# A dense stage whose products run one step ahead of their residual, with the floor in front of the evacuation on ScalarE and the constant products in the adapter's bank

## The chip, the cores and the metric

The kernel runs on one core of a Trainium2 chip. The metric is the device time of one execution in microseconds (us), as the median of several runs. The profile is one execution, recorded by the hardware; its times count from its first instruction.

## The reference, cut to what matters

4096 tokens of width 256 pass through two layers. Layer 0 adds a feed-forward block of inner width 704 with fake-quantised activations and weights. Layer 1 sends each batch of 512 tokens through an adapter that the batch's language id chooses, normalises, and adds the two best of nine experts for each token.

```python
# layer 0, the end of it: h is quantised to whole steps of one scale
h = act_fake_quant(silu(gate) * up, clip_down)     # clip(round(h / scale), -128, 127) * scale
x = x + einsum('bsi,hi->bsh', h, weight_fake_quant(w_down))
# layer 1, conditioning
hid = relu(einsum('bsh,bha->bsa', x, W1[lang]) + b1[lang])
y = x + einsum('bsa,bah->bsh', hid, W2[lang]) + b2[lang]
n = (y - mean(y)) * rsqrt(var(y) + 1e-5) * gamma[lang] + beta[lang]
# layer 1, experts
w, e = top_k(softmax(n @ Wr), 2)                   # weights normalised to sum 1
x = x + sum over the two of w * (silu(n @ Wg[e]) * (n @ Wu[e])) @ Wd[e]
```

## The kernel before, in words

Every engine has its own program, written out by hand; an engine works through its list in order, and `w.wait_ge(name, value)` makes it stand until a semaphore has that value. The stretches follow each other: the first layer's gate and up products (until about 102 us of the profile), the **dense stage** (about 102 to 210 us), and the experts' tiles.

The dense stage takes the 4096 tokens in 16 pieces of 256, numbered s; a batch b has two of them. What a piece needs, in order of data:

- ScalarE `shift_h` (L899) scales the products silu(gate)*up and rounds them by a large constant; for s >= 2 (`EARLY`) ScalarE's `floor_h` (L906) takes the constant off again and cuts at -128, and VectorE's `clip_h` (L1210) cuts at 127 and writes `hq`. For s = 0 and 1 VectorE does it all (L1205, L1207). `hq` has two buffers.
- TensorE `dense_down` (L639) multiplies `hq` by the quantised down weights into bank s % 2 of PSUM; VectorE's `residual` (L1197) scales, adds the input `xk` (loaded by SyncE, L413) and writes `x1T`.
- TensorE `logits_and_rows` (L617) turns `x1T` into token rows and adds gate columns, in banks 2 to 5; `adapter_in` (L628) is the adapter's first product, in bank 7. ScalarE's `evac_x1` (L912) takes the rows out, which SyncE stores (L418), and `relu` (L920) takes the adapter's. TensorE's `adapter_out` (L651) adds the second product to the rows.
- VectorE's `gain` (L1235, L1241) reads these rows; ScalarE's `squares` (L894) sums their squares; VectorE's `variance` (L1217), GpSimd's `power` (L1638), then VectorE's `logits` (L1251) and `affine` (L1261) finish the normalised row.
- For each batch VectorE's `route` (L1266 to L1292) picks two experts, ScalarE's `second_weight` (L936) takes an exponential for it, TensorE's `rank` (L603) counts the places, VectorE's `positions` (L1223, L1226) and `payload` (L1297 to L1317) make rows and places, and GpSimd's `scatter` (L1645) sends the rows to memory, four indirect DMAs a step.

The loops count steps i, and each engine has another piece of each kind in one step:

- TensorE (L813): `logits_and_rows(i-2)`, `adapter_in(i-2)`, `dense_down(i-1)`, `adapter_out(i-2)`, and in odd steps from 5 on `rank`.
- ScalarE (L1028): `squares(i-4)`, `shift_h(i)`, `evac_x1(i-2)`, `relu(i-2)`, `adapter_gate` in odd steps (L926), `floor_h(i)`, `scale_beta` in even steps (L931), `second_weight` in odd ones.
- VectorE (L1540): `residual(i-2)`, `clip_h(i-1)`, `variance(i-4)`, `positions` (even), `gain(i-3)`, `logits(i-4)`, `affine(i-4)`, then `route` in odd steps and `payload` in even ones. In step 16 the order of the experts follows (L1319), which the first weight loads wait for.
- GpSimd (L1722): `power(i-4)`, `scatter`. SyncE (L507): `load_xk(i)`, `store_x1(i-2)`, and in odd steps the six loads of a batch's adapter (L402 to L407).

`keep_busy(n, bank)` (L566) issues n products of constants, 512 columns each, whose result nobody reads. They stand in front of `logits_and_rows`, four in each step (six in the first) behind the wait for the squares, into the bank that the squares have read; and three in `rank` into bank 6.

Of the kernel before, what the change touches and what calls it, by code (L numbers as in the profile page):

```python
# [40 lines left out]
def build_program(nc, xT, id0, id1, low, clips, wg, wu, wd, W1, b1, W2, b2, gam, bet,  # L41
                  LT, Wr, Wg, Wu, Wd, out):
    ctx = ExitStack()
    with ctx:
# [223 lines left out]
        EARLY = 2  # L268
# [100 lines left out]
        ST = 16  # L369
# [182 lines left out]
        def _(e):  # L552
            w = Once(e)
# [10 lines left out]
            def keep_busy(n, bank):  # L564
                for _ in range(n):
                    e.matmul(ps[:, bank, :], onesb, onesb.rearrange("p (a n) -> p a n", a=1).to_broadcast([P, 4, P]), start=True, stop=True)  # L566
# [26 lines left out]
            def rank(b):  # L593
                oh = OH[:, b % 2, :]
                w.wait_ge("pos", b)
                w.wait_ge("xb", XB_UN)
                if b < last:
                    keep_busy(3, 6)
                w.wait_ge("oh", b + 1)
                for t in range(5):  # L600
                    o = 9 * t if t < 4 else 64
                    for u in range(min(t + 1, 4)):
                        m = e.matmul(ps[:, 6, 128 + o:128 + o + 9], tri if u == t else onesb, oh[:, 9 * u:9 * u + 9],  # L603
                                     start=(u == 0), stop=(u == min(t, 3)))
                m.then_inc(S["rk"], 1)

            def logits_and_rows(s):
                b = s // 2
                w.wait_ge("sq", s - 1)
                w.wait_ge("rg", RG_ALL)  # L610
                w.wait_ge("const", POOL_TG)
                w.wait_ge("xb", XB_UN)
                keep_busy(4 if s else 6, 2 + 2 * (s % 2))
                w.wait_ge("x1T", s + 1)
                for t in range(2):
                    for k in range(2):
                        m = e.matmul(psY(s, t)[:, P * k:P * k + P + EC], x1T[:, s % 2, k, P * t:P * t + P],  # L617
                                     TG[:, b, 0:P + EC] if k else TG[:, b, EC:2 * EC + P],
                                     start=(k == 0), stop=True, skip_group_check=True)
                m.then_inc(S["px"], 1)  # L620

            def adapter_in(s):
                b = s // 2
                w.wait_ge("x1T", s + 1)
                w.wait_ge(f"par{b % 3}", 96 * use(b, 3))
                w.wait_ge("relu", s)
                for k in range(2):
                    m = e.matmul(ps[:, 7, 0:256], W1S[:, b % 3, 64 * k:64 * k + P], x1T[:, s % 2, k, :], start=(k == 0), stop=(k == 1))  # L628
                m.then_inc(S["hd"], 1)

            def dense_down(s):
                w.wait_ge("sc", KH)
                w.wait_ge("sil", 6 * NB)
                w.wait_ge("hq", hq_after(s))
                w.wait_ge("x1T", s - 1)
                w.wait_ge("edge", 6)
                for k in range(2):
                    for c in range(6):
                        m = e.matmul(ps[:, s % 2, 256 * k:256 * k + 256], wdT[:, c, P * k:P * k + P], hq[:, s % 2, c, :],  # L639
                                     start=(c == 0), stop=(c == 5))  # L640
                m.then_inc(S["pd"], 1)

            def adapter_out(s):
                b = s // 2
                w.wait_ge("relu", s + 1)
                w.wait_ge("x1", s + 1)
                w.wait_ge("one", 1)
                w.wait_ge(f"par{b % 3}", 96 * use(b, 3))
                w.wait_ge("w2s", b + 1)
                for t in range(2):  # L650
                    m = e.matmul(psY(s, t)[:, 0:H + EC], hT1[0:65, s % 2, P * t:P * t + P], W2S[0:65, b % 3, 0:H + EC],  # L651
                                 start=False, stop=True, skip_group_check=True)
                m.then_inc(S["ad"], 1)
# [140 lines left out]
            for n in range(6 * NB):  # L794
                b, c = divmod(n, 6)
                s = n % 4
# [13 lines left out]
            across(KX + 2)  # L810
            keep_busy(18, 0)

            for i in range(1, 17):  # L813
                if i == 2:
                    dense_down(1)
                if i >= 2:
                    logits_and_rows(i - 2)
                    adapter_in(i - 2)
                if i <= ST and i != 2:
                    dense_down(i - 1)  # L820
                if i >= 2:
                    adapter_out(i - 2)
                if i >= 5 and i % 2 == 1:
                    rank((i - 5) // 2)
            logits_and_rows(ST - 1)
# [33 lines left out]
        def _(e):  # L859
            w = Once(e)  # L860
# [36 lines left out]
            def shift_h(s):  # L897
                w.wait_ge("sc", KH)
                e.activation(hB_of(s), hB_of(s), ACT.Copy, bias=MAGIC, scale=sc[:, 3:4]).then_inc(S["hy"], 1)  # L899

            def floor_h(s):
                w.wait_ge("hy", s + 1)
                w.wait_ge("pd", s - 1)
                w.wait_ge("const", POOL_NEG)
                w.wait_ge("gu", 6 * NB)
                e.activation(hq[:, s % 2], hB_of(s), ACT.Relu, bias=negm).then_inc(S["hu"], 1)  # L906
# [108 lines left out]
            for n in range(6 * NB):  # L1015
                b, c = divmod(n, 6)
                s = n % 4
# [10 lines left out]
            for i in range(18):  # L1028
                if i >= 4:
                    squares(i - 4)  # L1030
                if i < ST:
                    shift_h(i)
                if i >= 2:
                    evac_x1(i - 2)
                    relu(i - 2)
                if i % 2 == 1 and i < ST:
                    adapter_gate(i // 2)
                if EARLY <= i < ST:
                    floor_h(i)
                if i % 2 == 0 and 2 <= i < ST + 2:  # L1040
                    scale_beta(i // 2 - 1)
                if i >= 5 and i % 2 == 1:
                    second_weight((i - 5) // 2)
            squares(ST - 2)
            piece_sum(0)
            piece_sum(1)
            piece_hi(0)
# [31 lines left out]
        def _(e):  # L1079
            w = Once(e)  # L1080
# [437 lines left out]
            for n in range(6 * NB):  # L1518
                b, c = divmod(n, 6)
                s = n % 4  # L1520
# [18 lines left out]

            for i in range(1, 18):  # L1540
                rb, odd = divmod(i - 5, 2)
                if i == 2:
                    clip_h(1)
                if i >= 2:
                    residual(i - 2)
                if i <= ST and i != 2:
                    clip_h(i - 1)
                if i >= 4:
                    variance(i - 4)
                if i >= 5 and odd:  # L1550
                    positions(rb)
                if i >= 3:
                    gain(i - 3)
                if i >= 4:
                    logits(i - 4)
                    affine(i - 4)
                if i >= 5:
                    (payload if odd else route)(rb)
                if i == 16:
                    order_experts()  # L1560
                    first_tiles()
# [242 lines left out]
```

## Time and profile before

| | |
|---|---|
| runs | 671.92, 674.07, 676.13 us; median 674.07 |
| profiled execution | 676.61 us, span 674.9 us |
| busy: TensorE, VectorE, ScalarE, GpSimd | 604.3, 506.7, 441.5, 370.4 us |
| mean granted TensorE clock | 0.961 of full speed |
| from 190 to 200 us | TensorE 8.87 us, VectorE 8.78, ScalarE 8.26, GpSimd 7.30 of 10 |

A line of the timeline is: start, length, engine, line of the program, operation, what it writes and reads with its shape, how many were merged; in square brackets how long the engine had been idle before it and what ended that. Starts of two instructions on one engine can lie closer than the first one's length, since the engine overlaps them; the distance of the starts is then what the first one costs its engine. A granted clock of 1.00 is TensorE's upper level, 2.4 GHz, and 0.50 its lower, 1.2 GHz.

### The profile page before, as it was taken

To read this page: it belongs to the slowest core of one execution; us is meant where nothing else is said; L and a number is where in the kernel's file an instruction comes from. 1 tells how busy PE (TensorE), PEld (TensorE's weight loads), DVE (VectorE), ACT (ScalarE), POOL (GpSimd) and SP (SyncE) were. 2 spreads that over 40 slices of the span, in tenths; PEclk is the share of its full clock that TensorE was granted. 3 is DMA by queue.
4 is the path that set the end of the run, shared out by engine and by line. 5 is a ranking of instruction groups with operands and counts; after the bars stand their busy time and mean duration, and the time that the engine had idled before them with its cause. 6 is when DMAs were issued, how large, how long until landed. Compare 5 with 4: busy or idle time off the path is not lost.

```text
span 674.9 us, 16036 instructions
## 1 busy us (share of the span) xinstructions
PE 604.3 (90%) x4394; PEld 414.2 (61%) x4398; DVE 506.7 (75%) x1373; ACT 441.5 (65%) x744; POOL 370.4 (55%) x573
## 2 busy tenths in 40 slices
PE   7998889887997257899999999999999999999994
PEld 2343336664675135677777777777777777777773
DVE  4769994786787749889888889888777666666652
ACT  3659975885784355787887787778665444444442
POOL 4106650155577675566666665766666555555544
PEclk9989998999897568999999999999999999999998
DMA  8812001255456645999998899985775556766552
GB/s 274 265 33 70 1 0 48 87 161 188 152 192 215 212 156 136 180 233 202 177 197 195 162 178 191 181 161 108 148 159 109 112 111 113 112 112 114 104 90 31
DMA packets 157300, 95.67 MB, mean 142 GB/s; under 512 B 107924, under 2 KB 150436, under 8 KB 157220
## 3 DMA queue, kind: packets, MB, share of 16 engines
q1 hardware_dynamic: 142900, 76.12, 46.2%
q0 software_dynamic: 13696, 18.51, 16.0%
q8 instruction: 43, 0.70, 0.4%
q14 instruction: 37, 0.30, 0.1%
q10 hardware_dynamic: 624, 0.03, 0.1%
HBM read 44.72 MB, written 24.68 MB: 103 GB/s over the span
## 4 chain that ended last, share of the span: by engine, by line
PE 51%; DVE 15%; issue 12%; POOL 8%; ACT 5%; DMA 3%; another core or an unknown queue 2%; SPq 1%; POOLq 1%; DVEq 0%; ACTq 0%
PE ps L693 29%; PE ps L744 15%; POOL rows L1645 5%; DVE big L1526 2%; PE ps L672 2%; PE ps L566 2%; DVE big L1363 1%; DVE small L1188 1%; POOL small L1638 1%; DMA small<-small 1%; DMA big<-in_LT 1%; PE ps L805 1%; DVE small L1479 1%; ACT big L950 1%
## 5 line engine op out<-in xcount | busy, mean ns | idle before, releaser
L693 PE MATMUL ps<-big,small 128*128 x1608 | 251.8, 313 | 2.7 <-ACT big L964 1.4
L693 PEld LDWEIGHTS ps<-big,small 128*128 128x128 f16 x1608 | 157.0, 98 | 81.2 <-issue 4.8
L1683 POOL DMA_INDIRECT out<-small x67 | 110.4, 1647 | 139.0 <-DVE small L1488 133.0
L744 PE MATMUL ps<-big,small 128*128 x1105 | 131.3, 273 | 0.2 <-DMA small<-small 0.2
L744 PEld LDWEIGHTS ps<-big,small 128*128 128x128 f16 x1105 | 105.2, 98 | 11.7 <-issue 0.4
L970 ACT ACTIVATE small<-small 128x704 f16<-128x704 f32 x67 | 52.6, 785 | 77.4 <-DVE small L1463 75.7
L1479 DVE SCALAR_TENSOR_TENSOR small<-small 128x64 f16<-128x64 f32 (+1 forms) x134 | 72.7, 584 | 20.0 <-ACT small L974 20.0
L1463 DVE SCALAR_TENSOR_TENSOR small<-ps,small 128x704 f32<-128x704 f32 x67 | 63.5, 948 | 24.7 <-PE ps L693 23.1
L974 ACT ACTIVATE small<-small 128x704 f16<-128x704 f32 x67 | 59.1, 882 | 27.9 <-DVE small L1473 27.9
L1645 POOL DMA_INDIRECT rows<-small x64 | 66.6, 1040 | 19.0 <-issue 19.0
L1656 POOL TENSOR_SCALAR small<-small 128x1 f32<-128x1 f32 x67 | 70.9, 1058 | 0.0
L566 PE MATMUL ps<-small 128*128 128x512 bf16 x179 | 49.7, 411 | 9.5 <-ACT small L894 4.7
L1653 POOL COPY small<-small 128x1 int32<-128x1 int32 x67 | 55.9, 834 | 0.0
L964 ACT ACTIVATE small<-ps,small 128x704 f32<-128x704 f32 x67 | 55.5, 828 | 0.0
L1631 POOL TENSOR_TENSOR big<-small 128x512 f32<-128x512 f32 x24 | 30.9, 1289 | 44.7 <-ACT small L1024 44.7
L950 ACT ACTIVATE big<-big,small 128x1408 f16<-128x1408 f32 (+1 forms) x24 | 36.0, 1501 | 29.6 <-DVE small L1352 28.3
L1363 DVE SCALAR_TENSOR_TENSOR big<-big,small 128x704 f16<-128x704 f32 (+3 forms) x45 | 45.7, 1023 | 4.9 <-ACT big L950 4.8
L1638 POOL TENSOR_TENSOR small<-small 128x2 f32<-128x2 f32 x16 | 11.4, 713 | 58.0 <-DVE small L1217 55.2
L566 PEld LDWEIGHTS ps<-small 128*128 128x128 bf16 x179 | 16.8, 104 | 36.8 <-issue 14.4
L1488 DVE TENSOR_SCALAR small<-ps,small 128x256 f32<-128x256 f32 x67 | 36.1, 538 | 1.7 <-PE ps L718 1.6
L1021 ACT ACTIVATE small<-ps,small 128x512 f32<-128x512 f32 x48 | 34.4, 838 | 1.4 <-PE ps L800 1.4
L944 ACT ACTIVATE big<-big 128x1408 f16<-128x1408 f32 (+1 forms) x24 | 33.6, 1399 | 0.0
(256 smaller groups left out, 1047.0 us busy)
## 6 DMA issues: line engine op xcount, KB each, us to landing
small<-rows SPq DMA_DIRECT2D x67, 130.0 KB
big<-in_Wg SPq DMA_DIRECT2D x8, 704.0 KB, 5.3
big<-in_Wu SPq DMA_DIRECT2D x8, 704.0 KB
big<-in_Wd SPq DMA_DIRECT2D x8, 640.0 KB
big<-in_xT SPq DMA_DIRECT2D x8, 512.0 KB, 6.2
small<-in_xT SPq DMA_DIRECT2D x16, 256.0 KB
out<-big SPq DMA_DIRECT2D x16, 256.0 KB
rows<-small SPq DMA_DIRECT2D x13, 130.0 KB, 8.4
```

The lines of the kernel that those rows point to most:

```text
L566: e.matmul(ps[:, bank, :], onesb, onesb.rearrange("p (a n) -> p a n", a=1).to_broadcast([P, 4, P]), start=True, stop=True)
L693: m = e.matmul(ps[:, 2 * j + h, 0:352], xsT_(t)[:, 2 * xp + k, :], bigh[:, bass.ds(o + (4 * j + 2 * wp + k) * I + 352 * h, 352)], start=(n ...
L744: m = e.matmul(ps[:, 7, 0:H], hTE_(t)[:, hc_, :], bigh[:, bass.ds(o + 8 * I + (6 * wp + c) * H, H)], start=(n == 0), stop=(n == len(terms) ...
L964: e.activation(hid_(t).rearrange("p (a n) -> p a n", a=2), ps[:, 0:2, 0:352], ACT.Silu, scale=factor(t, 0)).then_inc(S["sg"], 1)
L970: e.activation(hh_(t)[:, 0:I], hid_(t), ACT.Abs, accum_out=hc_of(t)[:, 0:1]).then_inc(S["ha"], 1)
L974: e.activation(hh_(t)[:, 0:I], hid_(t), ACT.Copy, scale=hc_of(t)[:, 2:3]).then_inc(S["hhi2"], 1)
L1463: e.scalar_tensor_tensor(v, ps[:, 2:4, 0:352], factor(t, 1), v, ALU.mult, ALU.mult).then_inc(S["hid"], 1)
L1479: m = e.scalar_tensor_tensor(hh_(t)[:, o:o + b_ - a_], hid_(t)[:, a_:b_], hc_of(t)[:, 2:3], hh_(t)[:, a_:b_], ALU.mult, ALU.subtract)
L1645: e.indirect_dma_start(out=Xs[:, :], out_offset=bass.IndirectOffsetOnAxis(ap=posI[b % 4][:, k, t:t + 1], axis=0), in_=pay[b % 4][:, t, :], ...
L1653: e.tensor_copy(tok_(t), x_[:, 259:260].bitcast(I32)).then_inc(S["wc"], 1)
L1656: e.tensor_scalar(w_[:, 0:1], x_[:, 258:259], slotF[:, t:t + 1], 1.0, ALU.is_equal, ALU.subtract).then_inc(S["wc"], 1)
L1683: e.indirect_dma_start(out=out[:, :], out_offset=bass.IndirectOffsetOnAxis(ap=tok_(t), axis=0), in_=yw_(t), in_offset=None, compute_op=ALU ...
```

## The change

On TensorE the two first `dense_down` run ahead of the loop, and step i has `dense_down(i)` where it had `dense_down(i-1)`. On VectorE `clip_h(i)` stands where `clip_h(i-1)` stood. On ScalarE `floor_h(i)` moves from behind the relu to right behind `shift_h(i)`, ahead of `evac_x1(i-2)`; `second_weight` moves from the end of odd steps to the even step that follows, ahead of the evacuation. The constant products in front of `logits_and_rows` become two instead of four, go to bank 7 and wait for the relu of the piece before, ahead of the wait for the squares; in the first step there are none. In `rank` one remains of three.

```diff
--- before.py
+++ after.py
@@ -595,7 +595,7 @@
                 w.wait_ge("pos", b)
                 w.wait_ge("xb", XB_UN)
                 if b < last:
-                    keep_busy(3, 6)
+                    keep_busy(1, 6)
                 w.wait_ge("oh", b + 1)
                 for t in range(5):
                     o = 9 * t if t < 4 else 64
@@ -606,11 +606,13 @@
 
             def logits_and_rows(s):
                 b = s // 2
+                w.wait_ge("relu", s)
+                if s:
+                    keep_busy(2, 7)
                 w.wait_ge("sq", s - 1)
                 w.wait_ge("rg", RG_ALL)
                 w.wait_ge("const", POOL_TG)
                 w.wait_ge("xb", XB_UN)
-                keep_busy(4 if s else 6, 2 + 2 * (s % 2))
                 w.wait_ge("x1T", s + 1)
                 for t in range(2):
                     for k in range(2):
@@ -810,16 +812,14 @@
             across(KX + 2)
             keep_busy(18, 0)
 
-            for i in range(1, 17):
-                if i == 2:
-                    dense_down(1)
-                if i >= 2:
-                    logits_and_rows(i - 2)
-                    adapter_in(i - 2)
-                if i <= ST and i != 2:
-                    dense_down(i - 1)
-                if i >= 2:
-                    adapter_out(i - 2)
+            dense_down(0)
+            dense_down(1)
+            for i in range(2, 17):
+                logits_and_rows(i - 2)
+                adapter_in(i - 2)
+                if i < ST:
+                    dense_down(i)
+                adapter_out(i - 2)
                 if i >= 5 and i % 2 == 1:
                     rank((i - 5) // 2)
             logits_and_rows(ST - 1)
@@ -1030,18 +1030,19 @@
                     squares(i - 4)
                 if i < ST:
                     shift_h(i)
+                if EARLY <= i < ST:
+                    floor_h(i)
+                if i >= 6 and i % 2 == 0:
+                    second_weight((i - 6) // 2)
                 if i >= 2:
                     evac_x1(i - 2)
                     relu(i - 2)
                 if i % 2 == 1 and i < ST:
                     adapter_gate(i // 2)
-                if EARLY <= i < ST:
-                    floor_h(i)
                 if i % 2 == 0 and 2 <= i < ST + 2:
                     scale_beta(i // 2 - 1)
-                if i >= 5 and i % 2 == 1:
-                    second_weight((i - 5) // 2)
             squares(ST - 2)
+            second_weight(6)
             piece_sum(0)
             piece_sum(1)
             piece_hi(0)
@@ -1539,12 +1540,13 @@
 
             for i in range(1, 18):
                 rb, odd = divmod(i - 5, 2)
-                if i == 2:
+                if i == 1:
+                    clip_h(0)
                     clip_h(1)
                 if i >= 2:
                     residual(i - 2)
-                if i <= ST and i != 2:
-                    clip_h(i - 1)
+                if 2 <= i < ST:
+                    clip_h(i)
                 if i >= 4:
                     variance(i - 4)
                 if i >= 5 and odd:
```

## Rows read from the trace of the kernel before

**Rows 1.** The page, part 2: TensorE's busy tenths in 40 slices of the span.

```profile
PE   7998889887997257899999999999999999999994
```

**Rows 2.** Windows: length, busy us (count) of PE, PEld, DVE, ACT, POOL; clock, DMA.

```profile
119.99:156.69 36.70, 32.49 (x229) 24.93 (x228) 30.05 (x125) 31.48 (x59) 15.22 (x17) 1.00 0.47 145
```

**Rows 3.** Timeline of ScalarE, steps 4 to 7.

```profile
123.06 0.60 ACT L912 ACTIVATE big<-ps 128x512 f32<-128x512 f32 x1 [0.60 <-PE ps L617]
123.92 0.47 ACT L920 ACTIVATE small<-ps,small 64x256 f32<-64x256 f32 x1 [0.27 <-PE ps L628]
124.30 1.56 ACT L906 ACTIVATE big<-big,small 128x1536 bf16<-128x1536 f32 x1
125.77 0.49 ACT L931 ACTIVATE small<-small 128x256 f32<-128x256 f32 x1
126.16 0.45 ACT L894 ACTIVATE small<-ps,small 128x256 bf16<-128x256 f32 x1
...
127.06 1.57 ACT L899 ACTIVATE big<-big,small 128x1536 f32<-128x1536 f32 x1
...
138.39 0.46 ACT L894 ACTIVATE small<-ps,small 128x256 bf16<-128x256 f32 x1
```

**Rows 4.** Timeline of TensorE, step 4.

```profile
121.05 1.04 PE L566 MATMUL ps<-small 128*128 128x512 bf16 x4 [0.82 <-ACT small L894]
121.92 1.10 PE L617 MATMUL ps<-small,big 128*128 128x138 f32 x8
122.86 1.03 PE L628 MATMUL ps<-big,small 128*128 128x256 f32 x4
123.72 1.47 PE L639 MATMUL ps<-big,small 128*128 128x256 bf16 x12
125.03 1.07 PE L651 MATMUL ps<-small 65*128 65x266 f32 x4
```

**Rows 5.** Timeline of VectorE, an odd step (9) up to the next one's residual.

```profile
151.51 0.55 DVE L1210 TENSOR_SCALAR big<-big 128x1536 bf16<-128x1536 bf16 x1
...
152.46 0.88 DVE L1241 SCALAR_TENSOR_TENSOR small<-ps,small 128x256 f32<-128x256 f32 x2
...
157.02 0.87 DVE L1197 SCALAR_TENSOR_TENSOR big<-ps,small 128x256 f32<-128x256 f32 x2
```

**Rows 6.** Timeline, hand-overs: ScalarE to VectorE, and VectorE to TensorE.

```profile
114.03 1.56 ACT L906 ACTIVATE big<-big,small 128x1536 bf16<-128x1536 f32 x1
...
115.62 0.56 DVE L1210 TENSOR_SCALAR big<-big 128x1536 bf16<-128x1536 bf16 x1 [4.19 <-ACT big L906]
...
210.28 0.87 DVE L1197 SCALAR_TENSOR_TENSOR big<-ps,small 128x256 f32<-128x256 f32 x2
...
211.20 1.21 PE L617 MATMUL ps<-small,big 128*128 128x138 f32 x8 [2.72 <-DVE big L1197]
```

**Rows 7.** Timeline, start: residual(0), TensorE after product 1, residual(4).

```profile
109.25 0.88 DVE L1197 SCALAR_TENSOR_TENSOR big<-ps,small 128x256 f32<-128x256 f32 x2 [1.48 <-PE ps L639]
...
110.36 1.46 PE L566 MATMUL ps<-small 128*128 128x512 bf16 x6
...
132.15 0.87 DVE L1197 SCALAR_TENSOR_TENSOR big<-ps,small 128x256 f32<-128x256 f32 x2
```

**Rows 8.** Timeline, two waits late in the stage: ScalarE's and VectorE's.

```profile
165.51 0.60 ACT L912 ACTIVATE big<-ps 128x512 f32<-128x512 f32 x1 [6.35 <-remote]
...
198.25 0.37 DVE L1251 SCALAR_TENSOR_TENSOR small<-small 128x9 f32<-128x9 f32 x2 [0.65 <-POOL small L1638]
```

**Rows 9.** Timeline of TensorE, products behind gaps of two to three us.

```profile
212.24 1.79 PE L628 MATMUL ps<-big,small 128*128 128x256 f32 x4
...
252.58 3.02 PE L693 MATMUL ps<-big 128*128 128x352 f16 x12 [2.34 <-issue]
...
258.45 1.97 PE L693 MATMUL ps<-big 128*128 128x352 f16 x12 [2.42 <-DVE big L1463]
```

**Rows 10.** Windows: the stretch behind the gap that ended at 211.20 us.

```profile
212.50:215.00 2.50, 1.94 (x5) 1.08 (x4) 2.26 (x12) 1.01 (x2) 1.89 (x3) 0.50 1.04 380
```

## The prediction, made before the change was run

> **What bounds the kernel now.** I read the page first: in its 40 slices of 16.9 us TensorE stands at nine tenths or more from the 18th on [rows 1], so a dense stage that ends earlier or later moves the whole end one for one; nothing behind it has room to absorb a shift, and the expert order that starts the weight loads is made in VectorE's step 16. Then the busy times by stretch for three pairs of steps inside the dense stage [rows 2]: TensorE 32.49 of 36.70 us, ScalarE 31.48, VectorE 30.05. No engine is full, so a loop of waits sets the pace, and the timelines show which. In ScalarE's [rows 3] the evacuation stands idle 0.60 us for TensorE's product L617; in TensorE's [rows 4] the constant products stand 0.82 us for ScalarE's squares. So the loop today is squares, four constant products, L617, evacuation, relu, floor, next squares. Two steps take 138.39 - 126.16 = **12.23 us** [rows 3].
>
> VectorE hangs beside this loop: it waits for nothing in most steps, and gain, which feeds the squares of the *next* ScalarE step, is done long before it is asked for. That slack is what I watch below.
>
> **The change, part by part.** I call step i what the three loops call i; odd steps end in route on VectorE, even ones in payload.
>
> *Constant products.* Four become two in each step, three become one before a rank, six vanish before the first L617. One is 121.92 - 121.05 = 0.87 us for four, so 0.22 us [rows 4]. The four stood in the loop, behind the squares; the two stand behind relu(s-1), for which adapter_out has waited already, so no wait is added and 0.87 us a step leaves *this* loop.
>
> *Product one step ahead.* dense_down(i) now needs clip_h(i) instead of clip_h(i-1), and adapter_out(i-2) is queued behind it. Its consumer, gain(i-2), comes a full VectorE step later, so that costs nothing. residual no longer waits for L639. Its xk load is issued after the residual two steps earlier, as now; SP issues no more and waits for the same things.
>
> *Clip and floor one step ahead.* This is the part that decides. clip_h(i) now runs in VectorE's step i, and needs floor_h(i), which ScalarE runs in *its* step i behind squares(i-4) and shift_h(i). squares(i-4) needs gain(i-4) of VectorE's step i-1. Behind clip_h(i) on VectorE are variance, gain(i-3), logits, affine and route. So gain, squares, shift, floor, clip, gain becomes a chain through both engines once a step. And in an even step ScalarE has evac_x1, relu and scale_beta ahead of the next squares, and these wait for L617, so for the residual, which stands behind the route of the odd step. The new loop goes around once in two steps:
>
> - clip of an odd step to the residual of the even one (variance, gain, logits, affine, route between): 157.02 - 151.51 = 5.51 us [rows 5];
> - residual to L617: 211.20 - 210.28 = 0.92 us [rows 6];
> - L617 to relu, with adapter_in between: 123.92 - 121.92 = 2.00 us [rows 3, 4];
> - relu 0.38 us, scale_beta 126.16 - 125.77 = 0.39 us, squares 127.06 - 126.16 = 0.90 us [rows 3];
> - shift 1.57 us [rows 3] and a hand-over of 0.03 us, floor to the next clip 115.62 - 114.03 = 1.59 us [rows 6].
>
> The sum is **13.29 us**, against 12.23 us today: +1.06 us a pair. From residual(4) to residual(14), steps 6 to 16, there are five pairs: **+5.3 us**.
>
> *Start of the stage.* Product 0 is done at 109.25 us, where its residual starts; dense_down(1) by 110.36 us, where the fillers begin [rows 7]. floor_h(2) then runs at 109.25, clip_h(2) at 110.8. L617 starts near 110.4 without the six fillers, relu(0) 2.00 later, beta after it, shift(3) at 113.2, clip_h(3) 3.2 later at 116.4. From a clip to the end of gain are 152.46 + 0.88 - 151.51 = 1.83 us [rows 5], and on to the next clip 0.03 + 0.90 + 1.60 + 1.59 = 4.12 us: clip_h(4) at 122.3, clip_h(5) at 128.3, residual(4) at 133.8 instead of 132.15 [rows 7], less some 0.1 us for the variance that step 3 lacks: **+1.5 us**. (Up to the first squares the stage runs ahead; the chain through gain eats that in two steps.)
>
> *Smaller terms.* Step 16 has no clip any more: -0.5 us, its length [rows 5]. At 198.25 VectorE waited 0.65 us for GpSimd's power [rows 8], which stands behind four scatters; longer pairs give GpSimd that room back: -0.65 us. second_weight moves into ScalarE's idle time in front of L617 in even steps, about 3 us before payload asks for it: 0; the last one goes behind squares(14), worth at most a few tenths.
>
> The loop alone: 1.5 + 5.3 - 0.5 - 0.65 = **+5.6 us**.
>
> *The clock.* TensorE, so far just behind VectorE, now runs ahead of it and has fewer fillers. In odd steps, counted from clip, product (1.31), adapter_out (1.07) [rows 4] and one filler are done 3.2 us on; the one-hots of route come after 5.5 us [rows 5]. That leaves a gap of 2.3 us once a pair, with L617 and adapter_in of the loop right behind it. I go by three gaps of about that size in the trace. After 2.72 us [rows 6] adapter_in took 1.79 us for its four instead of 1.03, and the granted clock of that stretch is 0.50, the lower level of 1.2 GHz [rows 4, 9, 10]. After 2.34 us twelve products took 3.02 us; after 2.42 us the same twelve took 1.97 [rows 9], so that time it held. If the clock falls under L617 and adapter_in, their 1.80 us of issue [rows 4] doubles: a price of 0 to 1.8 us a pair, 0 to 9.0 us in all. Gaps of 2.34 and 2.42 us stand on either side, so I take the middle: **+4.5 us**.
>
> The sum is 5.6 + 4.5 = **+10.1 us**. The profiled execution took 676.61 us around its span of 674.9, 2.5 us over the median of the three runs; the difference carries over to the median: 674.07 + 10.1 = **684.2 us**.
>
> **The rivals.**
>
> *The loop, and a clock that holds:* 674.07 + 5.6 = 679.7 us. For it: the one gap of 2.42 us, and the filler that still stands in front of the gap. Against: two of three gaps. Chance 0.24.
>
> *The clock falls in every pair:* 5.6 + 9.0 gives 688.7 us. For it: the gap recurs at the same place of each pair. Against: the twelve products at 1.97 us, and the pair's other products keep TensorE busy. Chance 0.13. The Trainium skill, "TensorE: Matmul & The Clock Gate", section "HAM oscillation — how this bites in real kernels", says the same of loops whose group of products is shorter than the wait for the next: the lower rate then comes back every round. By that rule each pair pays; the trace agrees for two gaps of three.
>
> *The two-step loop is not what binds, only the one-step chain:* 1.83 + 4.12 = 5.95 us a step, 11.9 us a pair, 12.4 with route in front of the residual; the five pairs then give about 0 and the rest 1.5 - 1.15, so 674.4 us, no change. It holds if relu and scale_beta end no later than gain in the even step; by the rows they end 0.8 us later. This is also what comes out if residual's freed wait was never worth anything. Chance 0.13.
>
> *Faster:* the stage goes at its engines' own pace. This needs floor to be done before the residual ahead of clip ends, in both steps of a pair; then nothing waits for gain, ScalarE loses its 0.60 and 0.27 us of idle a step [rows 3], and TensorE its filler. ScalarE's own work is 31.48 / 3 = 10.5 us a pair [rows 2], and GpSimd, already late once at 12.23 us [rows 8], stops it before that; I put the pair half way, at 11.4 us: 5 x 0.8 + 1.3 for the first six fillers + 0.5, so 5.8 us less, 668.3 us. Against: the chain needs 4.12 us after gain, and in even steps VectorE has only affine, logits, payload and a residual to do meanwhile. Chance 0.09.
>
> On any of these lies one thing I can't price: at 165.51 ScalarE's evacuation stood 6.35 us where 0.60 is usual, for a releaser that the profile calls remote [rows 3, 8]. It may stay away or come twice: up to 5.8 us either way. Chance that it alone decides: 0.05.
>
> **Numbers.** Forecast 684.2 us, chance 0.36; its own range with the clock's bounds is 680 to 689. Over all cases 673 to 690 us leaves out the faster one and the far ends of the stall. About 1% (6.7 us) is what a measurement here can tell from no change. Slower by over that (above 680.8): the forecast, the falling clock and a little of the stall: 0.52. Within 1%: clock that holds, neutral chain, part of the faster case: 0.41. Faster by over 1% (below 667.3): the rest, 0.07.
>
> **What would show it.** Right: clip_h idles for ScalarE's floor in nearly every odd step; a pair takes 13.2 us or more between squares; evac_x1 waits over 1 us for L617 in even steps; TensorE has an idle gap over 2 us in front of L603, and L617 near 2 us long in some even steps. Wrong, if clip never waits for floor, if a pair falls below 12 us, or if the granted clock stays full from 120 to 200 us; the last takes 4.5 us off, the first two turn the sign.

## The result, and the profile after the change

The changed kernel takes **679.55 us** at the median of 42 runs (673.84 to 685.83), the kernel before 674.28 us in the runs beside them. Ratios leave out the slow runs, those over 1.5% above the fastest of the same kernel; here the ratio is **1.007, 95% interval 1.0053 to 1.0087**, so 4.7 us slower with an interval of 3.6 to 5.9. The forecast was 684.2 us, 10.1 us slower. The sign is right and the size is twice too large.

The profiled execution took 677.01 us around a span of 675.2. First one turn of the new loop, timeline of VectorE, TensorE and ScalarE together (columns as ahead of the prediction):

```profile
139.15 0.56 DVE L1211 TENSOR_SCALAR big<-big 128x1536 bf16<-128x1536 bf16 x1 [2.46 <-ACT big L906]
...
144.63 0.87 DVE L1198 SCALAR_TENSOR_TENSOR big<-ps,small 128x256 f32<-128x256 f32 x2
144.77 0.51 PE L603 MATMUL ps<-small 128*128 128x9 bf16 x14 [2.39 <-issue]
...
145.65 1.18 PE L619 MATMUL ps<-small,big 128*128 128x138 f32 x8
...
146.86 0.60 ACT L912 ACTIVATE big<-ps 128x512 f32<-128x512 f32 x1 [1.65 <-PE ps L619]
...
147.73 0.47 ACT L920 ACTIVATE small<-ps,small 64x256 f32<-64x256 f32 x1 [0.27 <-issue]
...
148.50 0.46 ACT L894 ACTIVATE small<-ps,small 128x256 bf16<-128x256 f32 x1
...
151.00 1.58 ACT L906 ACTIVATE big<-big,small 128x1536 bf16<-128x1536 f32 x1
...
152.61 0.56 DVE L1211 TENSOR_SCALAR big<-big 128x1536 bf16<-128x1536 bf16 x1 [1.86 <-issue]
```

Read it as a ring: clip of an odd step (L1211) had waited 2.46 us for floor; 5.48 us on comes the even step's residual (L1198), 1.02 us on its product L619, 2.08 us on relu (L920), 0.77 us on the squares, 2.50 us on the floor (L906), 1.61 us on the next odd clip. The profile names no releaser for that clip's 1.86 us of idle time, but the floor ahead of it ends at 152.58 us, 0.03 us earlier. 152.61 - 139.15 = 13.46 us, where the prediction's sum was 13.29. In the kernel before clip waited for floor twice, 4.19 us where the stage begins [rows 6] and 0.61 us behind the late evacuation of [rows 8], and the evacuation waited 0.60 us for its product [rows 3]; here it waits 1.65.

All of clip's waits from 120 to 205 us, the view of line L1211 (instructions, shortest/median/longest ns, first and last start, then what ended the idle time ahead of them: us, times):

```profile
L1211 DVE TENSOR_SCALAR big<-big x12: 552/561/742, 119.8 to 197.6; 128x1536 bf16<-128x1536 bf16 x12
its engine sat idle before it (us, times) until:
  ACT big L906: 18.3, 6
  issue: 1.9, 1
```

One pair further on the same gap in front of the one-hots (L603) ends differently. Timeline of TensorE and ScalarE, and the windows of the two gaps (columns as in [rows 2]; the last but two is the granted clock):

```profile
158.18 0.54 PE L603 MATMUL ps<-small 128*128 128x9 bf16 x14 [2.35 <-issue]
...
159.38 2.05 PE L619 MATMUL ps<-small,big 128*128 128x138 f32 x8
...
161.22 1.91 PE L630 MATMUL ps<-big,small 128*128 128x256 f32 x4
161.47 0.60 ACT L912 ACTIVATE big<-ps 128x512 f32<-128x512 f32 x1 [2.80 <-PE ps L619]
```

```profile
144.80:149.80 5.00, 5.00 (x45) 4.05 (x46) 4.62 (x21) 3.09 (x10) 3.68 (x4) 1.00 0.66 183
158.20:163.20 5.00, 5.00 (x30) 3.98 (x31) 4.52 (x20) 1.09 (x4) 3.70 (x4) 0.50 0.56 171
```

After 2.39 us of idle the granted clock is 1.00 and L619 takes 1.18 us; after 2.35 us it is 0.50, the lower level, and L619 takes 2.05, L630 1.91. Both stand on the ring, and that pair is 15.5 us long. So two of the prediction's steps are there to be seen: the loop, and a clock that falls in some pairs.

What is not there is the distance to the kernel before. The measure is the view of residual's line from residual(4) to residual(14), five pairs; each residual is two instructions, so 11 of them are x22, and the distance of the first start to the last is 0.4 us more than five pairs. First the changed kernel, then the kernel before in the profile that the prediction used:

```profile
L1198 DVE SCALAR_TENSOR_TENSOR big<-ps,small x22: 470/476/480, 131.2 to 203.5; 128x256 f32<-128x256 f32 x22
its engine sat idle before it (us, times) until:
who waited for it (us, times):
```

```profile
L1197 DVE SCALAR_TENSOR_TENSOR big<-ps,small x22: 473/477/485, 132.2 to 202.5; 128x256 f32<-128x256 f32 x22
its engine sat idle before it (us, times) until:
  PE ps L639: 4.6, 4
  remote: 0.5, 1
```

72.3 us against 70.3. "Remote" is the profile's name for a releaser that it can't find: no instruction or transfer that it knows ended where the wait did. By the 12.23 us a pair of [rows 3] the kernel before should have needed 61.6. The experiments ask which of the two figures is the kernel's own.

### The profile page after: what moved, and what is told of

Read it like the earlier page. It is cut to its first block, busy times and chain, and to the rows that moved or that the text cites. A ratio compares the mean times of both kernels' runs of the same rounds, so it can differ in the third digit from the quotient of the medians.

```text
span 675.2 us, 15950 instructions
## 1 busy us (share of the span) xinstructions
PE 596.9 (88%) x4344; PEld 410.8 (61%) x4348; DVE 506.1 (75%) x1373; ACT 442.9 (66%) x744; POOL 373.0 (55%) x573
## 4 chain that ended last, share of the span: by engine, by line
PE 58%; DVE 14%; issue 9%; ACT 8%; DMA 4%; POOL 2%; SPq 2%; another core or an unknown queue 1%; POOLq 1%; DVEq 0%; ACTq 0%
PE ps L695 31%; PE ps L746 16%; PE ps L674 2%; DVE big L1527 2%; ACT big L899 2%; PE ps L641 2%; ACT big L906 2%; PE ps L619 1%; DMA small<-small 1%; DVE small L1189 1%; DMA big<-in_LT 1%; ACT small L894 1%; DVE big L1364 1%; PE ps L566 1%
## 5 line engine op out<-in xcount | busy, mean ns | idle before, releaser
L1647 POOL DMA_INDIRECT rows<-small x64 | 66.3, 1036 | 19.0 <-issue 19.0
L1658 POOL TENSOR_SCALAR small<-small 128x1 f32<-128x1 f32 x67 | 73.9, 1104 | 0.0
L566 PE MATMUL ps<-small 128*128 128x512 bf16 x129 | 38.0, 417 | 1.4 <-POOL small L1690 1.4
L807 PE MATMUL ps<-small 128*128 128x512 bf16 x94 | 28.3, 381 | 5.8 <-DVE big L1527 5.5
```

The lines of the kernel that those rows point to most:

```text
L1647: e.indirect_dma_start(out=Xs[:, :], out_offset=bass.IndirectOffsetOnAxis(ap=posI[b % 4][:, k, t:t + 1], axis=0), in_=pay[b % 4][:, t, :], ...
L1658: e.tensor_scalar(w_[:, 0:1], x_[:, 258:259], slotF[:, t:t + 1], 1.0, ALU.is_equal, ALU.subtract).then_inc(S["wc"], 1)
```

## The experiments

Each timed kernel is set against runs of the kernel before on the same chip, since chips differ by some us.

**Both kernels profiled again**, unchanged.

> The kernel before once more, for its profile. Theory A (the clock and the loop both count in the changed kernel, and the kernel before was read too low because its undisturbed pairs were taken as its usual ones): residual(4) to residual(14) takes clearly more than five pairs of 12.23 us (61.2 us) again, as the 69.9 us of the first profile. Rival B (the 6.35 us stall of the first profile is rare; the loop alone explains the measured 5.3 us): this stretch takes 61 to 63 us.

> The changed kernel once more, for its profile. Theory A: residual(4) to residual(14) takes 70 to 74 us, pairs of 13.4 us where the granted clock is full and 14.5 to 15.5 us where it falls, in two to four of the five pairs. Rival B: at most one pair falls and the stretch takes 67 to 68 us.

672.81 us for the kernel before, 673.81 for the changed one, one run of each. Their stages, by the same view:

```profile
L1197 DVE SCALAR_TENSOR_TENSOR big<-ps,small x22: 475/477/484, 132.2 to 196.8; 128x256 f32<-128x256 f32 x22
its engine sat idle before it (us, times) until:
  remote: 2.9, 2
  PE ps L639: 1.2, 3
```

```profile
L1198 DVE SCALAR_TENSOR_TENSOR big<-ps,small x22: 472/477/480, 131.2 to 202.4; 128x256 f32<-128x256 f32 x22
```

64.6 us and 71.2. The kernel before again has residuals that wait for remote; the changed kernel has none.

**More constant products in front of every rank.**

```diff
                 if b < last:
-                    keep_busy(1, 6)
+                    keep_busy(10, 6)
```

> The changed kernel with ten constant products instead of one in front of rank's wait for the one-hots, 2.17 us of work in a gap of 2.35 us. Theory A: the granted clock stays full under L619 and L630 in the dense stage, all pairs take 13.4 us, and the time falls by about 4.7 us against the changed kernel, to some 675 us, close to the kernel before. Rival B (the clock costs nothing at the median): it stays within 1.5 us of the changed kernel, 678 to 681 us.

Ratio 1.010, interval 1.0052 to 1.0149: not faster than the changed kernel. The stage did become 67.6 us, all pairs 13.4 to 13.5, but the ten products of the last rank ran at the lower clock, 3.30 us, in front of the experts' first products. That is a cost of its own, which the next run leaves out.

**The same, but one product in the last rank.**

```diff
                 if b < last:
-                    keep_busy(1, 6)
+                    keep_busy(10 if b < 6 else 1, 6)
```

> The changed kernel with ten constant products instead of one in front of rank for batches 0 to 5, and one in the last rank of the stage (the run with ten in all of them ran its last ten at the lower clock, 3.30 us, right in front of the experts' tiles). Residual(4) to residual(14) was 71.9 and 70.8 us in the two profiles of the changed kernel and 67.2 with ten constant products everywhere. Theory 'the clock counts in full': the stage falls to 67 to 68 us again and the time with it, by 3.5 to 4.5 us, to 1 to 2 us over the kernel before. Rival 'given back behind the stage': the stage falls, the time stays about 5 us over the kernel before.

Ratio 1.0061, interval 1.0028 to 1.0094. Its stage, and its windows:

```profile
L1198 DVE SCALAR_TENSOR_TENSOR big<-ps,small x22: 474/477/480, 131.0 to 198.5; 128x256 f32<-128x256 f32 x22
```

```profile
120.00:140.00 20.00, 17.41 (x118) 12.48 (x119) 14.68 (x61) 16.45 (x31) 2.34 (x4) 1.00 0.33 99
...
180.00:200.00 20.00, 18.32 (x133) 12.49 (x132) 16.18 (x70) 12.70 (x27) 14.63 (x16) 1.00 0.53 169
```

67.5 us, the clock full in these windows and in the two between: this is the two-step loop by itself, five pairs of 13.42. The stage came out as expected and the time did not: 4.1 us over the kernel before (1.9 to 6.3), where the theory had 1 to 2, so it can't be told from the changed kernel's 4.7 on another chip. The changed kernel's order is not quite free of late hand-overs either: behind the five pairs, at 202.31 us, an evacuation of this run stood 4.81 us for remote.

**Clip behind affine, adapter_out ahead of the product**, so that clip no longer stands in front of gain; the changed kernel otherwise.

```diff
                 logits_and_rows(i - 2)
                 adapter_in(i - 2)
+                adapter_out(i - 2)
                 if i < ST:
                     dense_down(i)
-                adapter_out(i - 2)
...
-                if 2 <= i < ST:
-                    clip_h(i)
...
+                if 2 <= i < ST:
+                    clip_h(i)
```

> The changed kernel with clip_h(i) behind affine(i-4) on VectorE instead of in front of variance, and adapter_out ahead of dense_down on TensorE; everything else as changed. Theory (the chain gain, squares, shift, floor, clip, gain sets the pace): the chain is cut, pairs fall from 13.4 to 11.5 to 12 us, the time falls to 667 to 671 us, below the kernel before. Rival (fewer constant products and the fallen clock are the cause, or GpSimd holds the pair at 12.2 us anyway): pairs stay at 13 us or more and the time stays over 676 us; with GpSimd as the bound, 672 to 675 us.

670.78 us, ratio 1.0006, interval 0.9969 to 1.0043: with the two moves the 4.7 us are gone. Its first pair is 11.2 us, but the later ones are 12.3 to 16.3; breaking the ring brings the kernel back to before, not below it.

**The constant products alone**, on the kernel before.

```diff
                 if b < last:
-                    keep_busy(3, 6)
+                    keep_busy(1, 6)
...
+                w.wait_ge("relu", s)
+                if s:
+                    keep_busy(2, 7)
                 w.wait_ge("sq", s - 1)
...
-                keep_busy(4 if s else 6, 2 + 2 * (s % 2))
```

> The kernel before with only the edit of the constant products: two behind the wait for relu, ahead of the wait for the squares, and one in front of rank. Theory of the prediction: 0.87 us a step leave the loop of the kernel before, but GpSimd's power and four scatters take 6.1 to 6.2 us a step in the run with the late clip, 12.3 us a pair, so no pair falls below that: 0 to 1.5 us less than before. Rival 'the four held the clock': TensorE's idle time in front of L617 grows to 1.7 us a step, the granted clock falls inside the stage, 1 to 5 us more than before.

667.66 us, ratio 0.9965, interval 0.9931 to 0.9999: 2.4 us faster (0.1 to 4.6), where the theory had 0 to 1.5 and the rival a loss. The gain lies at the start: from residual(0) to residual(4) 21.0 us, against 23.3 in the kernel before. Behind that the five pairs take 66.3 us, again with residuals waiting for remote (4.1 us in two).

**Smaller adapter loads**, in either kernel: four of the six loads of batches 3 to 7 cut to one partition, as the expectation says. These batches then use most of another batch's adapter.

```diff
+                if b >= 3:
+                    e.dma_start(W1S[0:1, r:r + 1, 0:P], ...).then_inc(s, 16)
...
```

> The kernel before, with the adapter loads of batches 3 to 7 cut to one partition each, except beta's (so these batches use the adapter of the batch three earlier, but for beta and the second bias; as many DMA issues, 256 KB less of 384 KB in each). Theory 'the kernel before has late hand-overs beside these loads, and the forecast's 12.23 us a pair left them out': residual(4) to residual(14) falls from 69.9 and 64.2 us (two profiles) to 61 to 63 us and the time by 2 to 6 us. Rival 'the late hand-overs come from the issues or from the scatters, or from nothing of the kind': within 1 us of before, with pairs over 13.5 us in the profile still.

> The changed kernel with the same cut of the adapter loads (same part of the computation changed). Theory 'late hand-overs in the kernel before only': the two-step loop of 13.4 us and the clock's falls stay, so the time is 4 to 6 us over the kernel before and 8 to 11 us over the kernel before with the same cut. Rival 'the loads disturb both alike': it falls as far as the kernel before with the cut does, and stays 5 us over that.

671.40 us, ratio 1.0033 (0.9994 to 1.0073), and 677.36 us, ratio 1.0136 (1.0084 to 1.0189). The first theory falls: the kernel before got no faster, still has one residual 2.7 us late for remote, and a stage of 65.4 us. The two stand 1.03% apart, 6.9 us.

**One adapter load instead of six** for the same batches, beta's, in either kernel.

```diff
+                if b >= 3:
+                    e.dma_start(bS[:, r, :], bet[bass.ds(v, 1)].partition_broadcast(P)).then_inc(s, 16)
+                    return
...
-                w.wait_ge(f"par{b % 3}", 96 * use(b, 3))
+                w.wait_ge(f"par{b % 3}", 80 + 16 * use(b, 3))
```

> The kernel before with one adapter load instead of six for batches 3 to 7, beta's (these batches use the adapter of the batch three earlier, but for beta). With the smaller loads but all six issues, SyncE's issues still stood 1.4 to 2.4 us in each odd step and positions or the residual was released when they went on. Theory 'SyncE's issues beside the scatters hold the hand-overs up': no pair over 13 us, residual(4) to residual(14) 61 to 63 us, the time 2 to 5 us under before. Rival 'the scatters alone, or neither': 64 us or more still, within 1 us of the run with the smaller loads (2.2 us over before).

> The changed kernel with the same one load instead of six. In its profiles SyncE's issues never stood over 1.0 us and every pair that was not 13.4 us long had a fall of the clock beside it. Theory 'only the kernel before loses to the issues': within 1.5 us of the changed kernel, and 7 to 10 us over the kernel before with one load. Rival 'both lose alike': the two stand 5 us apart as they do with six.

673.68 us, ratio 0.9985 (0.9948 to 1.0023), and 677.97 us, ratio 1.0056 (1.0022 to 1.009): 0.71% apart, as with six loads. The kernel before now shows three residuals late by 6.3 us in all and a stage of 69.7 us. So neither the bytes of these loads nor the number of their issues makes the late hand-overs by itself.

**The constant products and ScalarE's order, without the step ahead**: the kernel of the constant products alone with this edit more, `dense_down` and `clip_h` as in the kernel before.

```diff
                     shift_h(i)
+                if EARLY <= i < ST:
+                    floor_h(i)
+                if i >= 6 and i % 2 == 0:
+                    second_weight((i - 6) // 2)
                 if i >= 2:
                     evac_x1(i - 2)
...
-                if EARLY <= i < ST:
-                    floor_h(i)
...
-                if i >= 5 and i % 2 == 1:
-                    second_weight((i - 5) // 2)
             squares(ST - 2)
+            second_weight(6)
```

> The kernel before with two of the change's three parts: the constant products, and on ScalarE floor ahead of the evacuation and second_weight in the even step. Products and clip stay where they were, so floor has a whole step until clip asks for it. Theory 'the clip one step ahead makes the slow loop': no wait for floor on VectorE, the first steps 3 to 4 us shorter as with the constant products alone (25.55 us from the first shift to residual(4) against 29.02), then pairs of 12.2 to 13 us at GpSimd's pace; 1 to 4 us under before. Rival 'the floor ahead of the evacuation costs by itself, since evacuation and relu come later': 2 to 5 us over before.

**665.90 us, ratio 0.9891, interval 0.9835 to 0.9947**: 7.4 us faster than the kernel before, the fastest version and clearly under both. Clip never waits, and residual(4) comes 19.5 us behind residual(0), counted as above:

```profile
L1213 DVE TENSOR_SCALAR big<-big x13: 547/552/744, 116.3 to 192.6; 128x1536 bf16<-128x1536 bf16 x13
its engine sat idle before it (us, times) until:
who waited for it (us, times):
...
L1200 DVE SCALAR_TENSOR_TENSOR big<-ps,small x10: 475/478/485, 107.1 to 126.6; 128x256 f32<-128x256 f32 x10
...
L1200 DVE SCALAR_TENSOR_TENSOR big<-ps,small x22: 471/476/485, 126.2 to 192.2; 128x256 f32<-128x256 f32 x22
its engine sat idle before it (us, times) until:
  remote: 3.4, 2
```

So two of the change's three parts are worth having together, and the third, product and clip one step ahead, turns 7.4 us of gain into 4.5 of loss (the changed kernel in the next run, set against the same runs of the kernel before). What holds the five pairs at 66.0 us is argued and not shown: late hand-overs, and GpSimd, whose power and four scatters fill each step with gaps under 0.7 us once they have begun. Its timeline from one power (L1641) to the next, 5.99 us:

```profile
138.92 0.72 POOL L1641 TENSOR_TENSOR small<-small 128x2 f32<-128x2 f32 x1 [0.64 <-issue]
139.82 1.02 POOL L1648 DMA_INDIRECT rows<-small  x1 [0.19 <-issue]
...
143.93 0.96 POOL L1648 DMA_INDIRECT rows<-small  x1 [0.30 <-issue]
144.91 0.72 POOL L1641 TENSOR_TENSOR small<-small 128x2 f32<-128x2 f32 x1
```

**The changed kernel, timed again.**

> The changed kernel again, beside the others of this call. With ten constant products in front of the first six ranks it stood 4.1 us over the kernel before, interval 1.9 to 6.3, and its stage was 67.14 us from residual(4) to residual(14) with the clock full. Theory 'the clock counts in full': the changed kernel stands 3 to 5 us above that, 7 to 9 us over before. Rival 'the clock's falls cost the stage time but hardly the whole': 4 to 6 us over before.

679.84 us, ratio 1.0067, interval 1.0038 to 1.0096: 4.5 us over the kernel before. That is what the rival had, and not the 7 to 9 us of a clock that counts in full. Its profile has the clock fall in four of the five pairs (75.0 us).

**Clock and loop on one chip.** The kernel with ten constant products in the first six ranks again, the changed kernel, the changed kernel with none in the steps of the stage, and a third profile of the kernel before. The edit that takes them out:

```diff
-                if b < last:
-                    keep_busy(1, 6)
...
-                if s:
-                    keep_busy(2, 7)
```

> The changed kernel with ten constant products in front of the first six ranks, this time beside the changed kernel on the same chip. Theory 'clock and loop each cost about half': 2 to 5 us under the changed kernel and 1 to 3 us over before. Rival 'the loop alone is the whole': within 1.5 us of the changed kernel.

> The changed kernel once more, as the partner of the two others: 4 to 6 us over before by both theories; the time at the lower clock, from each run's mean granted clock, 62 to 68 us against 46 to 50 in the kernel before.

> The changed kernel with no constant products in the steps of the dense stage (neither the two behind relu nor the one in front of rank). None of them stands on the two-step loop. Theory 'the clock's falls in the stage count': it falls in more of the pairs, up to all five at 15.1 to 15.5 us, residual(4) to residual(14) 75 to 77 us, and the time is 2 to 5 us over the changed kernel. Rival 'given back behind the stage': the stage is as long, the time within 1.5 us of the changed kernel.

> The kernel before, one more profile. Theory 'its usual pair is not 12.2': residual(4) to residual(14) 64 to 70 us, with one to three pairs over 13 us behind hand-overs whose releaser the profile calls remote, as in the two profiles so far. Rival 'those two were accidents': 61 to 63 us.

| constant products | time, us | ratio to before (95%) | median granted clock | residual(4) to (14), us |
|---|---|---|---|---|
| ten | 670.58 | 1.0031 (0.9991 to 1.0071) | 0.963 | 67.6 |
| two and one, the change | 676.78 | 1.0092 (1.0057 to 1.0128) | 0.954 | 70.6 |
| none | 680.13 | 1.0147 (1.0089 to 1.0205) | 0.944 | 73.9 |
| the kernel before | 672.63 | 1 | 0.964 | 70.2 |

With the same order of the work the time climbs with the share of the lower clock, by 0.61% (4.1 us) from ten to the change and 0.55% (3.7 us) from there to none. From ten to none, 1.2%, the two intervals don't meet, so the lower clock does cost time; the size of either step alone is not settled, since its intervals meet. Three of four windows of the last; the fourth, from 140 to 160 us, has 0.91 as well:

```profile
120.00:140.00 20.00, 14.25 (x96) 11.23 (x96) 14.04 (x57) 16.01 (x29) 2.12 (x3) 0.91 0.34 99
...
160.00:180.00 20.00, 14.52 (x96) 12.29 (x97) 15.21 (x62) 12.35 (x22) 12.77 (x15) 0.80 0.54 160
180.00:200.00 20.00, 16.03 (x100) 12.43 (x98) 12.49 (x58) 15.27 (x27) 12.16 (x13) 0.86 0.65 190
```

And the kernel before, third profile, is again not at 61.6 us:

```profile
L1197 DVE SCALAR_TENSOR_TENSOR big<-ps,small x22: 474/478/485, 130.9 to 201.1; 128x256 f32<-128x256 f32 x22
its engine sat idle before it (us, times) until:
  PE ps L639: 3.9, 4
  remote: 2.6, 2
```

## Why the prediction was wrong, step by step

**The loop: right.** Its links summed to 13.29 us; the profile has 13.42 to 13.46, and each link lies within 0.1 us of its row (5.51 and 5.48, 0.92 and 1.02, 2.00 and 2.08, 1.59 and 1.61). Held at the full clock it runs at 13.42 us in all five pairs.

**The loop's price, +5.3 us: the step that failed.** The five pairs of the new loop were right, but they were set against five pairs of 12.23 us, read off two quiet steps [rows 3]. The kernel before took 70.3, 64.6 and 70.2 us in its three profiles, 68.4 on average, where five such pairs are 61.6 by the same count; the new loop alone takes 67.5. By the profiles the term is -0.9 us, not +5.3. The reason stood in [rows 8]: an evacuation 6.35 us late for a releaser called remote. The prediction named it, could not price it, gave it a chance of 0.05 and put zero into the sum. It is no accident: every profile of the kernel before has such hand-overs in the five pairs, none of the changed kernel's residuals waits for one. By the semaphore times in the three traces each of these waits ended with a signal of TensorE, 1.6 to 5.8 us behind the end of its product, and where a residual's wait also names its input load, that had landed at least 6 us earlier.

A late hand-over costs more than its wait. Behind the 6.35 us of [rows 8] the clock of the kernel before fell too (timeline of TensorE, and a window with the columns of [rows 2]):

```profile
170.96 2.05 PE L617 MATMUL ps<-small,big 128*128 128x138 f32 x8
```

```profile
160.00:180.00 20.00, 14.54 (x82) 10.23 (x83) 12.56 (x54) 10.42 (x20) 9.73 (x11) 0.83 0.39 127
```

The third profile has 0.84 from 180 to 200 us, behind a wait of 5.21 us; the second, with a full clock from 120 to 200 us, is the one of 64.6 us. So the change adds 1.2 us to each pair and takes late hand-overs, with the falls behind them, of about that size away. Why they go was not shown: GpSimd gets room in the longer pair, but no run took its scatters away.

**The clock, +4.5 us: right in kind, its size open.** The middle between never and always was an assumption, and that it fits is in part luck; the five pairs took 72.3, 71.2, 75.0 and 70.6 us in four profiles, 72.3 on average, 4.8 more than with the clock held. In the times it is less sure. On one chip the difference is 4.1 us (the intervals of the two ratios reach from about none to twice that), but the same kernel with ten products had 1.0061 on another, and the changed kernel's three ratios are 1.007, 1.0067 and 1.0092. A pair with a fall is 14.5 to 15.5 us long, so its price is 1.1 to 2.1 where 0 to 1.8 was given. The Trainium skill, "TensorE: Matmul & The Clock Gate", section "HAM oscillation — how this bites in real kernels", has loops whose products take less time than the wait for the next ones pay in every round. Here the gap is 2.4 us of a pair of 13.4, so the prediction stretched that rule to this loop; by the traces the loop paid in two to four pairs of five.

**The start, +1.5 us: nearly right.** From residual(0) to residual(4), start to start, the changed kernel takes 24.1 us, the kernel before 22.9: +1.2. Residual(4) itself came at 131.2 us and not at the foretold 133.8, since residual(0) stood at 107.0 and not at 109.25 [rows 7]; in the third profile of the kernel before it stands at 108.0.

**The small terms.** Logits waited 0.65 us for GpSimd's power [rows 8] and does not wait for it in the changed kernel, as foretold. But this gives nothing on top of the five pairs: the wait lies between residual(12) and residual(14), a pair of 12.20 us, no longer than a quiet one. Step 16 lost its clip: from residual(14) to residual(15) the changed kernel takes 7.7 us and the kernel before 8.0, so -0.3 where -0.5 was foretold.

From residual(0) to residual(15) the kernel before takes 101.0, 95.1 and 100.6 us, 98.9 on average, and the changed kernel 103.8, 102.6, 106.5 and 102.0, 103.7 on average: 4.8 us more, beside 4.7 measured in the time (3.6 to 5.9). In terms of the prediction that is 1.2 - 0.9 - 0.3 + 4.8 = +4.8 us.

Two things stay open. One profile of the kernel before differs from another by up to 6 us here, so that the two figures meet this closely is partly luck. And by these terms the kernel with the clock held should stand level with the kernel before, while its two ratios put it 2.1 and 4.1 us above, the second clear of none. By these times, less 0.9 us for the start and the clip, the loop's price would be +1.2 or +3.2 us: also under +5.3, but not below zero.

**The rivals.** The time, 679.55 us, is that of "the loop, and a clock that holds" (679.7), and that mechanism is refuted: the clock did not hold. That rival's number is right by luck, since it has the same wrong baseline and leaves out the clock, and the two errors cancel. "Only the one-step chain" and "faster" fall with the 13.4 us. "The clock falls in every pair" falls with the two to four of five. The stall, last in the list and without a price, is what the failed step left out of the baseline.

## What to carry to other kernels

Take the pace that a change is set against from the whole stretch, first row to last, and not from its quiet steps; a stall that recurs at no fixed place is part of the baseline, and a slower but roomier loop may be free of it. When a part is moved a step ahead, follow whom its wait holds up on its own engine: clip ahead of gain closed a ring through three engines, and the same change without that part was 1.1% faster than before. Constant products that stand off every path of waits may still buy time through the clock: here ten of them in a gap held it in all five pairs, for 4 us on one chip and too little to be told on another.

## What the runs showed of the hardware that was not expected

Hand-overs from TensorE that arrive late. In the third profile of the kernel before, timeline of four engines:

```profile
170.07 0.51 PE L603 MATMUL ps<-small 128*128 128x9 bf16 x14 [0.20 <-DVE small L1292]
...
171.29 1.10 PE L617 MATMUL ps<-small,big 128*128 128x138 f32 x8
...
172.36 0.01 SPq L406 DMA_DIRECT2D small<-in_gam  x1
...
172.64 1.02 POOL L1645 DMA_INDIRECT rows<-small  x1 [0.19 <-issue]
...
174.67 0.20 DVE L1223 TENSOR_TENSOR small<-ps,small 128x36 f32<-128x36 f32 x1 [3.02 <-remote]
...
176.86 0.60 ACT L912 ACTIVATE big<-ps 128x512 f32<-128x512 f32 x1 [5.21 <-remote]
```

The one-hots end at 170.58 us and positions, which waits for them, starts at 174.67; L617 ends at 172.39 and its evacuation starts at 176.86. SyncE's adapter loads and GpSimd's scatters are being issued meanwhile. The ends of products are modelled in the profile, so a product that ran late and a signal that came late can't be told apart here. Fewer bytes and fewer loads did not remove it; whether the scatters do it stays open.

And two gaps of TensorE of almost one length, 2.39 and 2.35 us, with the clock at its upper level behind the one and at the lower behind the other: the gap's length by itself does not say which.
